# Longer strings of filler matmuls at the seams of an eleven-stage transformer kernel, with the two quantisations joined

## The diff under test

The constant WARM goes from 18 to 30, and more places take their number of fillers from it: 30 becomes 60 at the start of the normalisation phase, 30 are put between the latent products and the transposes, 20 become 30 after the linear layer, four between its two groups go, and 6 become 15 in the latent attention. The two groups of the normalisation phase are quantised together, step by step in turns, and transposed and multiplied as a pair; the bias is added once a group is normalised. In the latent attention the v projection of the second batch entry moves from step -3 to step 8. The experts phases get a fourth opening filler of 512 columns and run the first gate and up pair behind the routing.

```diff
--- before.py
+++ after.py
@@ -45,7 +45,7 @@
 LAG = 2
 RING = 6
 QUARTERS = 4
-WARM = 18
+WARM = 30
 QUADS = H // 4
 QUADRANTS = tuple(slice(LATENT * n, LATENT * n + LATENT) for n in range(4))
 
@@ -325,7 +325,7 @@
         def _(pool):
             quad_constants(pool, a, sem)
             for g in range(first, GROUPS):
-                pool.wait_ge(quantised, g - first + 1)
+                pool.wait_ge(normed[g % 2], (g - first) // 2 + 1)
                 add_rows(pool, m.x[:, g * TPG:(g + 1) * TPG, :], m.bias_rows[:]).then_inc(biased, 1)
 
         def normed_by(n, g):
@@ -346,7 +346,7 @@
                 for _ in range(times):
                     nc.tensor.matmul(m.ps[:, 4, 0:P], m.ident[:], m.ident[:], start=True, stop=True)
 
-            keep_busy(30)
+            keep_busy(2 * WARM)
             pe.wait_ge(latent_in, 4 * 16)
             for h in range(H):
                 last = nc.tensor.matmul(m.ps[:, 0, h * LATENT:(h + 1) * LATENT], wq_t[:, h, :], k_up_t[:, h, :],
@@ -358,19 +358,20 @@
                                         start=True, stop=True)
             last.then_inc(latent_mm, 1)
             pe.wait_ge(latent_copied, 2)
+            keep_busy(WARM)
             if linear:
-                for g in groups:
-                    pe.wait_ge(quantised, g - first + 1)
-                    turn(g)
-                    pe.wait_ge(copied, g - first + 1)
-                    for t in range(TPG):
-                        at = g * BANK + t * P
-                        last = nc.tensor.matmul(m.ps[:, g, t * P:(t + 1) * P], m.xn_t[:, at:at + P],
-                                                m.ffn_wt[:], start=True, stop=True)
-                    last.then_inc(product, 1)
-                    if g % 2 == 0:
-                        keep_busy(4)
-                keep_busy(20)
+                for pair in groups[::2]:
+                    for g in (pair, pair + 1):
+                        pe.wait_ge(quantised, g - first + 1)
+                        turn(g)
+                    for g in (pair, pair + 1):
+                        pe.wait_ge(copied, g - first + 1)
+                        for t in range(TPG):
+                            at = g * BANK + t * P
+                            last = nc.tensor.matmul(m.ps[:, g, t * P:(t + 1) * P], m.xn_t[:, at:at + P],
+                                                    m.ffn_wt[:], start=True, stop=True)
+                        last.then_inc(product, 1)
+                keep_busy(WARM)
             for g in groups:
                 pe.wait_ge(normed[g % 2], normed_by(int(linear), g))
                 turn(g)
@@ -409,13 +410,11 @@
             if linear:
                 for g in groups[::2]:
                     normalise(g + 1)
-                    for one in (g, g + 1):
-                        if one == g:
-                            dve.wait_ge(normed[0], normed_by(0, g))
-                        flat = m.scratch[:, one * BANK:(one + 1) * BANK]
-                        if one > g:
-                            dve.wait_ge(normed[1], normed_by(0, one))
-                        quantise(nc, link, buffers, [(flat, flat, one - g)], TPG * NQ, quantised)
+                    for engine in normed:
+                        dve.wait_ge(engine, normed_by(0, g))
+                    flat = [m.scratch[:, i * BANK:(i + 1) * BANK] for i in (g, g + 1)]
+                    quantise(nc, link, buffers, [(one, one, half) for half, one in enumerate(flat)], TPG * NQ,
+                             quantised)
                 measure(True, 1)
             for g in groups[1::2]:
                 normalise(g)
@@ -1687,7 +1686,7 @@
                 ("top", 3): 4, ("out", 1): 6, ("out", 2): 8, ("out", 3): 12}
         uses = [(i * NS + at, kind, i, part) for i in range(ITEMS) for (kind, part), at in when.items()]
         uses += [(at, kind, b, part) for kind, b, part, at in
-                 (("k", 0, 0, -11), ("k", 0, 1, -6), ("v", 0, 0, -4), ("v", 1, 0, -3), ("k", 1, 0, -2), ("k", 1, 1, 2))]
+                 (("k", 0, 0, -11), ("k", 0, 1, -6), ("v", 0, 0, -4), ("k", 1, 0, -2), ("k", 1, 1, 2), ("v", 1, 0, 8))]
         uses.sort()
         use_of = {(kind, i, part): n for n, (_, kind, i, part) in enumerate(uses)}
         uses_at = {}
@@ -1822,7 +1821,7 @@
             for g in range(FIRST, END):
                 ahead, behind = chunks_at(g)
                 if 0 in ahead:
-                    for _ in range(6):
+                    for _ in range(WARM // 2):
                         nc.tensor.matmul(score[:, 0, 0:P], m.ident[:], m.ident[:], start=True, stop=True)
                 for c in ahead:
                     chunk(c)
@@ -2099,15 +2098,13 @@
                 for _ in range(times):
                     nc.tensor.matmul(m.ps[:, bank, :], m.ident[:], m.gate[:, 0:BANK], start=True, stop=True)
 
-            keep_busy(0, 3)
+            keep_busy(0, 4)
             turn(0, 0)
             for g in range(1, GROUPS):
                 turn(0, g)
-                if g == GROUPS - 1:
-                    gate_and_up(0)
                 route(g - 1)
             route(GROUPS - 1)
-            for i in range(1, AHEAD - 1):
+            for i in range(AHEAD - 1):
                 gate_and_up(i)
             turn_weights(0)
             gate_and_up(AHEAD - 1)
```

## What the kernel has to compute

```python
x = x + _L0_attn_a_ref(_layernorm(x), ...)
x = x + _L0_ffn_ref(_layernorm(x), L0_ffn_weight, L0_ffn_bias)
x = x + _L0_attn_b_ref(_layernorm(x), ...)
x = x + _L0_ffn_ref(_layernorm(x), L0_ffn_weight, L0_ffn_bias)
x = x + _L1_attn_a_ref(_layernorm(x), ...)      # latent attention
x = x + _L1_ffn_ref(_layernorm(x), ...)         # experts
x = x + _L1_attn_b_ref(_layernorm(x), ...)
x = x + _L1_ffn_ref(_layernorm(x), ...)

def _L0_ffn_ref(x, weight, bias):
    xq, xs = _mx_quantize(x2)      # blocks of 32 values: scale max|x| / 7.5, nearest value of a 6-bit grid
    wq, ws = _mx_quantize(w2)
    return (xq * xs) @ (wq * ws).T + bias
```

## Baseline

| | before |
|---|---|
| time, median of 3 | 2528.98 us (2528.62 to 2529.87) |
| profiled execution, time | 2528.98 us |
| profiled execution, span | 2527.3 us |
| mean granted TensorE clock | 0.983 |
| TensorE matmul busy | 2437.5 us (96%) |
| VectorE busy | 1509.5 us (60%) |
| ScalarE busy | 1218.2 us (48%) |
| GpSimd busy | 1262.7 us (50%) |

### Profiler output for the unedited kernel

How to read it: one execution, slowest core, us unless ns; L and a number is a source line. 1 busy time by engine, 2 the same in 40 slices (tenths; PEclk the granted TensorE clock), 3 DMA queues, 4 the chain that set the end, 5 groups by cost and what they waited for, 6 DMA issues and landing times. The chain is left out here.

```text
span 2527.3 us, 48804 instructions
## 1 busy us (share of the span) xinstructions
PE 2437.5 (96%) x20087; PEld 1283.1 (51%) x20087; DVE 1509.5 (60%) x2062; ACT 1218.2 (48%) x1830; POOL 1262.7 (50%) x824
## 2 busy tenths in 40 slices
PE   7999999999999999999998999999889999999989
PEld 4444444444444455545555666666555555555545
DVE  5666656777555675556655567676454555555544
ACT  4544545544554555455442344445345555445541
POOL 4877777777666654555554101000016555555530
PEclk9999999999999999999998799999999999999989
DMA  3000000000000000000001100000000000000000
GB/s 85 1 1 1 1 1 1 1 1 1 1 1 1 1 1 1 1 1 1 1 1 23 35 2 3 2 3 3 1 1 1 1 1 1 1 1 1 1 1 17
DMA packets 18658, 13.04 MB, mean 5 GB/s; under 512 B 3075, under 2 KB 17796, under 8 KB 18309
## 3 DMA queue, kind: packets, MB, share of 16 engines
q1 hardware_dynamic: 18436, 9.92, 1.6%
HBM read 8.87 MB, written 1.05 MB: 4 GB/s over the span
## 5 line engine op out<-in xcount | busy, mean ns | idle before, releaser
L1591 POOL TENSOR_TENSOR sums<-sums,p 128x1024 f32<-128x1024 f32 (+3 forms) x384 | 819.0, 2133 | 359.4 <-PE ps L1218 316.1
L1412 DVE TENSOR_REDUCE half_max<-ps 128x2 f32<-128x1024 f32 (+3 forms) x384 | 442.1, 1153 | 380.8 <-PE ps L1197 343.8
L1309 ACT ACTIVATE p<-ps 128x1024 f32<-128x1024 f32 (+3 forms) x384 | 348.0, 917 | 223.1 <-PE ps L1174 164.8
L1171 PE MATMUL ps<-q,k 64*128 64x512 f32 (+3 forms) x1792 | 428.1, 556 | 0.0
L919 POOL TENSOR_TENSOR sums<-sums,p 128x1024 f32<-128x1024 f32 (+3 forms) x160 | 277.6, 1735 | 182.6 <-PE ps L652 166.3
L1218 PE MATMUL ps<-p,v 128*64 128x512 f32 (+3 forms) x1536 | 336.9, 553 | 0.0
L1174 PE MATMUL ps<-max_row,pick 64*128 64x512 f32 (+3 forms) x896 | 326.3, 725 | 0.0
L817 DVE TENSOR_REDUCE half_max<-ps 128x2 f32<-128x1024 f32 (+3 forms) x128 | 130.0, 1019 | 155.4 <-PE ps L631 121.8
L1845 ACT ACTIVATE p<-ps 128x2048 f32<-128x2048 f32 (+1 forms) x80 | 136.6, 1708 | 165.4 <-PE ps L1738 93.7
L1197 PE MATMUL ps<-k_near,q_near 64*128 64x512 f32 (+2 forms) x896 | 195.4, 433 | 21.3 <-DVE half_max L1412 19.3
L1197 PEld LDWEIGHTS ps<-k_near,q_near 64*128 64x128 f32 x896 | 84.4, 185 | 223.0 <-issue 124.4
(11 more groups left out here) (298 smaller groups left out, 3959.8 us busy)
## 6 DMA issues: line engine op xcount, KB each, us to landing
q_w<-in_wq SPq DMA_DIRECT2D x3, 512.0 KB, 5.9
o_w<-in_wo SPq DMA_DIRECT2D x3, 512.0 KB, 8.2
x<-in_x SPq DMA_DIRECT2D x4, 256.0 KB, 3.6
k_w<-in_wk SPq DMA_DIRECT2D x2, 512.0 KB, 6.9
v_w<-in_wv SPq DMA_DIRECT2D x2, 512.0 KB, 8.0
out<-x SPq DMA_DIRECT2D x4, 256.0 KB, 2.3
p<-in_wq_t SPq DMA_DIRECT2D x1, 512.0 KB, 5.2
p<-in_w_out SPq DMA_DIRECT2D x1, 512.0 KB, 7.1
```

The lines of the kernel that those rows point to most:

```text
L1171: nc.tensor.matmul(out[:, head, 0:width], a.k[rows, owner(i) % 3, k * P:(k + 1) * P], a.q[rows, i % 3, s * BANK + lo:(s + 1) * BANK], star ...
L1309: act.activation(probabilities(g)[:, :, lo:BANK], score[g % 2][:, :, 0:BANK - lo], ACT.Exp)\
L1412: last = v.tensor_reduce(out, chunk_ps(c)[:, :, 0:hi - lo], AX.X, ALU.max, negate=True)
L1591: pool.tensor_tensor(sums, sums, probabilities(g)[:, :, lo:BANK], ALU.add).then_inc(summed, 1)
```

## Timing with the edit

Run time went up by 0.73%.

The changed kernel takes 2546.2 us (median of four, 2542.83 to 2547.62), beside 2528.8 us for the kernel before (2521.73 to 2529.87): a ratio of 1.0073 over the single runs, 95% interval 1.0052 to 1.0094. The profiled execution of the changed kernel took 2549.15 us, its span is 2547.4 us and its mean granted clock 0.982; it is 3 us above the median of its own kernel. The kernel is slower, as forecast, but by 17.4 us instead of 10, just above the top of the range.

A forecast was written before the change was run, and what follows sets the result against it. The seams between phases were taken to decide, where TensorE works in order and engines wait for each other: 12 + 2.8 + 2.2 - 1.6 - 5 = about +10 us, giving 2539 us, range 2530 to 2546.

The forecast's parts named there:

- the normalisation phase: Normalisation and quantised layer: new fillers delay both groups' products by 10 us, longer closing fillers add about 2; together +12 us.
- Joining the two quantisations: Normalisation phase: lies beside the critical path with the earlier bias; quantised rows ready at 1383.8 either way; no size given.
- Opening: Start of the kernel: 18 fillers took 7.13 us and the transposes follow at once; 12 more cost +2.8 us.
- Latent attention: Latent attention phase: nine more fillers +2.2 us, against 5 us gained in its ramp; forecast difference -2.8 us.
- the move of the v projection: Latent attention ramp: moving the projection later gives back 2 us.
- a higher clock in the ramp: Latent attention ramp: about 24 us at full clock would give back 10 to 12 us; 3 us expected.
- nine fillers: Latent attention: six fillers took 1.50 us; nine more cost +2.2 us.
- Experts phases: Both experts phases: one more filler, but one gate and up pair less ahead of routing; net -0.8 us each, -1.6 together.

## Looking back

### Why the direction was right and the size too small

**The main cause: filler matmuls in TensorE's order, ahead of work that was ready.** The prediction said that the normalisation phase would grow by 12 us through its fillers; it grew from 32.73 to 45.15 us, by 12.4. This was shown on the chip: with these strings alone put back (30, none, 20 in place of 60, 30, 30) the phase took 33.75 us and the kernel 2536.13 us, beside 2546.2 us for the changed kernel (ratios to the kernel before of 1.0038 and 1.0073, which is 9 us). With only the middle 30 taken out the phase took 37.89 us. That string ran 9.77 us in front of eight transposes whose data had been ready since 1385.74 us, and they started at 1397.35 us. The timeline shows it directly: the transposes follow the fillers with no wait on another engine. The price in the phase has a spread: with all the long strings it took 43.70 to 45.15 us over four executions, so the strings cost 10 to 11.4 us.

Of the filler strings only the part beyond the slack costs. The quantisation takes 21 to 23 us. With the short strings TensorE stood idle for 4.85 us until it was done, so that much of the thirty fillers added at the start was covered; the rest of them and the whole middle string were not.

Joining the two quantisations was called a side matter, with the quantised rows ready at the same time as before. VectorE's part got 1.5 us shorter, and both products now come at the end together; with the short strings the phase took 33.75 us against 32.73 us before, no more than its spread from one execution to another.

**Opening: right.** Twelve more fillers were put at 2.8 us. The transposes start 2.66 us later (18.35 in place of 15.69 us), and the next phase 2.65 us. The last normalised tile is ready at 15.96 us in both traces, so nearly all of it was exposed. Over the changed kernel and the five variants of it that keep the 30, the next phase began at 20.89 to 22.16 us, against 19.03 and 19.47 us with 18, so the cost is 1.4 to 3.1 us and the match to 0.15 us is partly luck.

**Latent attention: wrong by 5 us, the step that failed.** The prediction gave the move of the v projection 2 us and a higher clock in the ramp 3 us, against 2.2 us for nine fillers, and put the projection's cost in its new place at nothing. The phase went from 386.04 to 388.20 us. In this execution the ramp did end early, its first output product 5.7 us sooner with the fillers included, but 8.5 us were lost later: 2.5 for the projection at step 8 and 6.0 in a second stretch of half clock. Two things were wrong.

- The projection was priced as if it could vanish. At step 8, its new place, TensorE has almost nothing to wait for without it (busy for 17.50 of 17.54 us between two output products), and there the projection costs 2.5 us, 20.0 against 17.5 us between the same two products at full clock. Moved alone in the kernel before, it gave a ratio of 1.0006 (0.9997 to 1.0015): no gain. Put back alone in the changed kernel, it gave 2541.38 us in place of 2546.2 us, with a phase of 382.27 us, which would make the late place dearer still; the intervals of the two ratios, 1.0045 to 1.0075 and 1.0052 to 1.0094, overlap, and this size stays open.
- The clock in the ramp does not follow from the change. The changed phase ran in four executions with the same instructions, and its ramp was at half clock for 10, 20, 7 and 20 us; the phase took 388.20, 386.05, 384.23 and 385.51 us. The kernel before with only the projection moved, and still six fillers, had 10 us. So neither the 15 fillers nor the projection's place can be credited with the 10 us seen in the changed kernel's trace. The second stretch of half clock in that trace, 13.6 us, costs 6.0 us: two output products around it lie 26.0 us apart in place of 20.0. It was not there in two of the other three, and 1.6 us dear in the third. Part of the 3 us by which that execution exceeds its kernel's median may be this.

The nine fillers themselves came near the 2.2 us: with 20 us of half clock in the ramp each time, the phase took 384.14 us with six and 385.51 and 386.05 us with fifteen. The ramp's clock was priced too high. With the same instructions, 20.5 us at half clock instead of 10.2 us put the first output product 3.35 us later (40.52 against 37.17 us behind the start of the phase). That is 0.33 us for each microsecond, so an estimate for all 24 us is about 8 us, and not 10 to 12.

The Trainium skill, page "TensorE: Matmul & The Clock Gate", section "Part 1: The HAM clock gate", calls the moment at which the clock changes run-variable for one and the same kernel; it gives 500 ns either way, from run to run, for the change at the start of a kernel's matmuls. The traces here agree that the moment varies, and within a kernel it varied by far more: with one list of instructions in this phase the clock fell 13 to 18 us behind its start and came back at 25 or at 33.5 us.

**Experts phases: wrong in sign, through the price of the filler.** The prediction expected 0.8 us of gain from each, since a gate and up pair left the path ahead of the routing for one more filler. They took 1.52 and 0.81 us more. The filler was priced too low: the phase starts at half clock, its first twelve normalised tiles are ready within 4.2 us, and behind three fillers the first transposes already started at 4.08 us; with four the first transposes start 6.14 us behind the start of the phase, 2.06 us later, and 1.43 us later in the second experts phase. The order was priced too high. From the first transposes to the end of the first experts phase it took 82.47 us before and 81.93 us after, and 82.45 us in the changed kernel with the pair put back ahead; in the second 77.87, 77.25 and 77.89 us. So moving the pair behind the routing gained 0.5 to 0.6 us in each phase. Part of its gain was lost to the clock: with the pair gone the last 24 routing passes, 8 columns wide, follow each other with only four transposes between them, the clock goes from 1.00 to 0.50 just behind them, and the first gate matmuls take 1.82 us in place of 1.10. That is shown by the pair put back, where the clock stayed at 1.00. It fell behind the routing in all ten experts phases with the changed order, and in none of the six with the pair ahead. In one of the ten it stayed down for 6.8 us and the order cost 1.1 us. The kernel with the pair put back took 2549.36 us (2543.51 to 2550.11), no less than the changed one, so this is read from the phases alone.

**The sum.** Opening 2.65, stream 0.80, normalisation 12.42, latent 2.16, experts 1.52 and 0.81, attention -0.26 make the 20.1 us between the two profiled spans; the medians differ by 17.4 us. The forecast of 10 us had the 12 and the 2.8 about right, added 2.2 us for the latent fillers and took off 6.6 us of reliefs, 5 in the latent ramp and 1.6 in the experts phases; no net relief came from either. What stays open is the 0.8 us of the stream phase, whose instructions are unchanged; over eight executions it took 1341.70 to 1343.87 us, so it is within its spread. Open too is what sets the clock stretches of the latent ramp.

### What to carry to other kernels

Fillers on an in-order engine are free only as long as the data behind them isn't ready: compare the end of the string with the time at which the next operands are complete, and count everything beyond as cost. Here 9.8 us of fillers stood ahead of transposes and products that then ran 2.7 us faster. Price a moved piece of work by where it lands, at full cost if the engine is never idle there, and don't book a clock gain from one trace; look at several executions with the same instructions first. When two things change at the start of a phase, measure from a point between them, as from the first transposes here, before one of them is blamed.

### What was not expected of the hardware

Matmuls that are many but narrow went with a falling clock although TensorE was nearly always busy: behind the routing passes of 8 columns, with TensorE busy for 6.75 of 7.00 us, the clock fell to 0.52 in the next 3 us, and with 512-column matmuls among them it stayed at 1.00. The first was so in all ten experts phases with the one order, and the second in all six with the other. In the normalisation phase of the changed kernel the clock was at half from about 18.5 to 29 us behind the start, and taking thirty fillers out of that stretch left it where it was. The latent phase shows how much this can vary: the same instructions ran with 7 to 20 us at half clock in their ramp, and the kernel before ranges from 2521.7 to 2530.7 us over fifteen runs.
